# A spline of cubes becomes two sums of squares, in the spline stage of a four-layer kernel on eight cores

## What was changed

The input is normalised in place to `u`, centred on the middle knot. The cube of a clamp is its square times the clamp itself, which is `u` minus a knot, so the sum of cubes is written as `u` times one weighted sum of squares (weights `CB`, bank `PU`) plus another one (weights `CA`, bank `PF`). `cube` goes away. `add_up` sums each tile of squares twice, into two banks; `add_spline` multiplies `PU` plus a slope by `u` into `UB` and adds that to `PF` plus a level, four instructions a block in place of two. The knots that ScalarE clamps are now tiles 5 and 11 instead of 1, 4, 7 and 10. To make room for `PU`, the blocks of the first layer's rows and of the convolution go through a ring of three banks in place of four fixed ones, the addition `add_x1` is made by block, and the order of the work in `step` is changed on all three engines.

```diff
--- before.py
+++ after.py
...
+        self.CA, self.CB = pl.sb("ca", [128, KG, C]), pl.sb("cb", [128, KG, C])
+        self.f0, self.slope0 = pl.sb("f0", [128, 1]), pl.sb("slope0", [128, 1])
...
-                                                 1.0 if g == self.ACT_KNOT else -1.0, ALU.mult, ALU.mult))
-        self.link(dve, dve.tensor_scalar(self.minus_mid[:], mid, -1.0, None, ALU.mult))
+                self.link(dve, dve.tensor_scalar(self.CB[rows, g], self.ident[rows, rows], self.coef[rows, knot:knot + 1],
+                                                 1.0 if k < 2 else -1.0, ALU.mult, ALU.mult))
+                self.link(dve, dve.tensor_scalar(self.CA[rows, g], self.ident[rows, rows], self.coef[rows, knot:knot + 1],
+                                                 self.far[rows, g:g + 1], ALU.mult, ALU.mult))
 
...
-        TN = four[:, 2]
+        LEFT = four[:, 2]
...
-        PA = pl.ps("pa", 4 * 512)
+        PA = [pl.ps(f"pa{k}") for k in range(3)]
         PB = [pl.ps(f"pb{k}") for k in range(2)]
-        PF = pl.ps("pf")
+        PF, PU = pl.ps("pf"), pl.ps("pu")
...
-        CUT = range(keep.ACT_KNOT, TILES, KG)
+        CUT = (5, 11)
         CLAMPS = TILES - len(CUT)
 
-        def cube_made(eng, i, n):
-
-            eng.wait_ge(s_cube, TILES * i + n + 1)
+
+        BLOCKS = [("x1", 0), ("x1", 1), ("x1", 2), ("x3", 0), ("x1", 3), ("x3", 1), ("x3", 2), ("x3", 3)]
+
+        def block_use(kind, i, b):
+
+            return 4 * BLOCKS.index((kind, i)) + b
+
+        def block_bank(kind, i, b):
+
+            return PA[block_use(kind, i, b) % 3]
+
+        def block_free(eng, kind, i, b):
+
+            before = block_use(kind, i, b) - 3
+            if before >= 0:
+                (was, n), c = BLOCKS[before // 4], before % 4
+                eng.wait_ge(s_x1 if was == "x1" else s_x3, 4 * n + c + 1)
+
+        def squared(eng, i, n):
+
+            eng.wait_ge(s_q, TILES * i + n + 1)
...
-                    if n >= KG or not first(i):
-                        cube_made(act, i, n - KG)
+                    squared(act, i, n - 3)
...
-            def sides(i):
+            def sides(i, p):
 
                 act.wait_ge(s_tn, 2 * i + 2)
+                u = XT[p][:].rearrange("q w n -> q (w n)")
                 for half in range(2):
+                    if not first(i):
+                        copied(act, i - 1, half)
                     cols = slice(half * 1024, half * 1024 + 1024)
-                    act.activation(RIGHT[:, cols], TN[:, cols], ACT.Relu, bias=minus_mid[:]).then_inc(s_right, 1)
-                    act.wait_ge(s_right, 2 * i + half + 1)
-                    act.activation(TN[:, cols], TN[:, cols], ACT.Relu, bias=mid, scale=-1.0).then_inc(s_sides, 1)
+                    act.activation(RIGHT[:, cols], u[:, cols], ACT.Relu).then_inc(s_right, 1)
+                    act.activation(LEFT[:, cols], u[:, cols], ACT.Relu, scale=-1.0).then_inc(s_sides, 1)
 
             rows_back(0)
             turned(0, 0)
-            sides(0)
+            sides(0, 0)
             rows_back(1)
 
             def step(i, p, j):
                 for n in range(TILES):
                     square(i, n)
+                    if n in (1, 2, 3) and not first(i):
+                        after_conv(i - 1, 1 - p, j - 1 + p, {1: (0,), 2: (1, 2), 3: (3,)}[n])
+                    if n == 3 and not last(i):
+                        turned(i + 1, 1 - p)
+                    if n == 4 and later(i):
+                        rows3(i - 2)
+                    if n == 6 and not end(i):
+                        rows_back(i + 2)
                     if n == 8 and not last(i):
-                        sides(i + 1)
-                    if n == 2 and not last(i):
-                        turned(i + 1, 1 - p)
-                    if n == 5 and not first(i):
-                        after_conv(i - 1, 1 - p, j - 1 + p)
-                    if n == 6 and later(i):
-                        rows3(i - 2)
-                    if n == 8 and not end(i):
-                        rows_back(i + 2)
+                        sides(i + 1, 1 - p)
...
-            def add_x1(i, p, j):
-
-                dve.wait_ge(s_y, i + 1)
-                dve.wait_ge(x_in[p], 16 * (j + 1))
+            def add_x1(i, p, j, blocks):
+
+                if blocks[0] == 0:
+                    dve.wait_ge(x_in[p], 16 * (j + 1))
                 xg = X[p].rearrange("q (w o g) -> q g w o", o=4, g=8)
-                dve.tensor_tensor(xg, PA[:, :].rearrange("q (g w o) -> q g w o", g=8, o=4), xg,
-                                  ALU.add).then_inc(s_x1, 1)
+                for b in blocks:
+                    dve.wait_ge(s_y, 4 * i + b + 1)
+                    part = xg[:, 2 * b:2 * b + 2]
+                    dve.tensor_tensor(part, block_bank("x1", i, b)[:, :].rearrange("q (g w o) -> q g w o", g=2, o=4), part,
+                                      ALU.add).then_inc(s_x1, 1)
...
                 dve.wait_ge(s_rs1, i + 1)
-                if not first(i):
-                    copied(dve, i - 1, 0)
-                    copied(dve, i - 1, 1)
+                dve.tensor_tensor(dev1[:], ve1[:], rstd1[:], ALU.mult).then_inc(s_dev1, 1)
+                dve.wait_ge(s_dev1, i + 1)
+                dve.scalar_tensor_tensor(middle[:], dev1[:], mid, mean1[:], ALU.mult, ALU.add).then_inc(s_middle, 1)
+                dve.tensor_scalar(slope[p][:], dev1[:], slope0[:], None, ALU.subtract).then_inc(s_lines, 1)
+                dve.wait_ge(s_middle, i + 1)
+                dve.tensor_scalar(level[p][:], middle[:], f0[:], None, ALU.add).then_inc(s_lines, 1)
                 xi = XT[p][:].rearrange("q w (h d) -> q d w h", d=PAIR)
-                ti = TN.rearrange("q (w h d) -> q d w h", h=H, d=PAIR)
                 for d2 in range(PAIR):
-                    dve.tensor_scalar(ti[:, d2], xi[:, d2], mean1[:, d2:d2 + 1], rstd1[:, d2:d2 + 1],
+                    dve.tensor_scalar(xi[:, d2], xi[:, d2], middle[:, d2:d2 + 1], rstd1[:, d2:d2 + 1],
                                       ALU.subtract, ALU.mult).then_inc(s_tn, 1)
...
-                if n >= KG or not first(i):
-                    cube_made(dve, i, n - KG)
+                if n >= 3 or not first(i):
+                    squared(dve, i, n - 3)
                 dve.tensor_scalar(WK[n % 3], TT[:, b].rearrange("q w f -> q (w f)"), far[:, g:g + 1], 0.0,
                                   ALU.subtract, ALU.min).then_inc(s_w, 1)
 
-            def cube(i, n):
-
-                dve.wait_ge(s_q, TILES * i + n + 1)
-                q, w = QK[n % 4], WK[n % 3]
-                dve.tensor_tensor(q, w, q, ALU.mult).then_inc(s_cube, 1)
-
             def add_spline(i, p, b):
 
+                if b == 0:
+                    dve.wait_ge(s_lines, 2 * i + 2)
+                xi = XT[p][:, 4 * b:4 * b + 4].rearrange("q w (h d) -> q d w h", d=PAIR)
+                ui, fi = [t[:, :].rearrange("q (w h d) -> q d w h", h=H, d=PAIR) for t in (PU, PF)]
+                ub = UB[:].rearrange("q d (w h) -> q d w h", h=H)
+                dve.wait_ge(s_sumu, 4 * i + b + 1)
+                for d2 in range(PAIR):
+                    dve.scalar_tensor_tensor(ub[:, d2], ui[:, d2], slope[p][:, d2:d2 + 1], xi[:, d2], ALU.add,
+                                             ALU.mult).then_inc(s_ub, 1)
                 dve.wait_ge(s_sum, TILES * i + KG * b + KG)
-                xi = XT[p][:, 4 * b:4 * b + 4].rearrange("q w (h d) -> q d w h", d=PAIR)
-                fi = PF[:, :].rearrange("q (w h d) -> q d w h", h=H, d=PAIR)
                 for d2 in range(PAIR):
-                    dve.scalar_tensor_tensor(xi[:, d2], fi[:, d2], f0[:], xi[:, d2], ALU.add, ALU.add,
+                    dve.wait_ge(s_ub, 8 * i + 2 * b + d2 + 1)
+                    dve.scalar_tensor_tensor(xi[:, d2], fi[:, d2], level[p][:, d2:d2 + 1], ub[:, d2], ALU.add, ALU.add,
                                              accum_out=sum2[:, b, d2:d2 + 1]).then_inc(s_x2, 1)
...
-            add_x1(0, 0, 0)
+            add_x1(0, 0, 0, (0, 1, 2, 3))
             normalise(0, 0)
             deviations(0)
             variance1(0)
             scale_in(0, 0)
+            add_x1(1, 1, 0, (0, 1, 2, 3))
 
             def step(i, p, j):
                 q = 1 - p
-                clamp(i, 0)
-                clamp(i, 2)
-                if first(i):
-                    add_x1(1, 1, 0)
-                else:
+                for n in range(3):
+                    clamp(i, n)
+                if not first(i):
                     add_spline(i - 1, q, 3)
                 for n in range(TILES):
-                    cube(i, n)
-                    if n not in CUT and n < TILES - KG:
-                        clamp(i, n + KG)
+                    if n in (3, 6, 9):
+                        add_spline(i, p, n // KG - 1)
+                    if n + 3 < TILES and n + 3 not in CUT:
+                        clamp(i, n + 3)
                     if n == 0 and not first(i):
```

(128 more changed lines are left out.)

43 lines of the change are left out of this document (21 added, 22 removed).

## What the kernel has to compute

```python
def _L1_conv_ref(x, grid, W):
    bases = _spline_bases(x, grid, SPLINE_ORDER)          # 8 cubic B-splines on 12 knots
    return jnp.einsum('...ck,ck->...c', bases, W)

def _gn(v, G=16, eps=1e-5):
    g = v.reshape(B_, H_, W_, G, C_ // G)
    m = jnp.mean(g, axis=(1, 2, 4), keepdims=True)
    s = jnp.var(g, axis=(1, 2, 4), keepdims=True)
    return ((g - m) / jnp.sqrt(s + eps)).reshape(v.shape)

x = x + _L0_conv_ref(_gn(x), ...)      # spectral layer, 3-D
x = x + _L1_conv_ref(_gn(x), grid, W)  # spline
x = x + _L2_conv_ref(_gn(x), W, b)     # 3x3 convolution of signs
x = x + _L3_conv_ref(_gn(x), W)        # spectral layer, 2-D
```

## Where the time went without the edit

| | us |
|---|---|
| median of 3 runs | 1027.24 (1025.51 to 1030.58) |
| profiled execution, its own time | 1021.93 |
| profiled execution, span of the slowest core | 1019.9 |
| spans of the cores | 1000.3 to 1019.9 |
| granted clock, mean of a core | 0.805 to 0.814 |

### Profiler output for the unedited kernel

How to read it: one execution, slowest core, us unless ns; L and a number is a source line. 1 busy time by engine, 2 the same in 40 slices (tenths; PEclk the granted TensorE clock), 3 DMA queues, 4 the chain that set the end, 5 groups by cost and what they waited for, 6 DMA issues and landing times. The chain is left out here.

```text
span 1019.9 us, 16739 instructions; the slowest of 8 cores (1000.3 to 1019.9 us)
## 1 busy us (share of the span) xinstructions
PE 694.9 (68%) x6434; PEld 493.8 (48%) x6442; DVE 669.1 (66%) x1568; ACT 385.7 (38%) x673; POOL 174.7 (17%) x121
## 2 busy tenths in 40 slices
PE   3999999935844656656656653536767766688867
PEld 3999898933522333333333322422433524267756
DVE  5899798815852566665655642349999999944113
ACT  3787676812210111111111100248584876603111
POOL 2555454500100000000000000021013123020000
PEclk9999898977876777777777666666888877879879
DMA  8799999974999999999999992270817153541541
GB/s 274 208 289 272 310 306 312 275 213 148 337 309 348 337 334 334 352 337 327 348 341 332 343 338 86 75 216 17 200 43 165 42 135 76 153 146 59 152 125 82
DMA packets 69519, 231.90 MB, mean 227 GB/s; under 512 B 17888, under 2 KB 42336, under 8 KB 56000
## 3 DMA queue, kind: packets, MB, share of 16 engines
q1 hardware_dynamic: 65624, 223.62, 69.7%
q0 software_dynamic: 1152, 5.77, 1.6%
q10 hardware_dynamic: 2664, 1.44, 0.6%
HBM read 193.66 MB, written 19.92 MB: 209 GB/s over the span
## 5 line engine op out<-in xcount | busy, mean ns | idle before, releaser
L685 PE MATMUL B_pm<-L_w,B_sz 128*32 128x256 f32 x2016 | 179.7, 519 | 137.5 <-DMA L_w<-in_L_conv_w 132.3
L685 PEld LDWEIGHTS B_pm<-L_w,B_sz 128*32 128x32 f32 x2016 | 80.4, 142 | 219.2 <-issue 103.6
L637 DVE TENSOR_TENSOR B_cross<-B_pm,L_diag 128x1024 f32<-128x1024 f32 x64 | 78.4, 1225 | 147.2 <-PE B_pm L685 146.2
L602 ACT ACTIVATE B_sz<-B_pd 32x256 f32<-32x256 f32 x128 | 47.9, 374 | 223.0 <-PE B_pd L666 220.3
L500 PE MATMUL A_ph<-A_fh,A_xn 128*128 128x68 f32 x1024 | 131.3, 284 | 0.0
L500 PEld LDWEIGHTS A_ph<-A_fh,A_xn 128*128 128x128 f32 x1024 | 129.2, 202 | 2.6
L1660 PE MATMUL C_pf<-C_cube,K_cw 128*32 128x512 f32 x384 | 66.6, 777 | 46.5 <-DVE C_cube L1447 30.2
L1447 DVE TENSOR_TENSOR C_cube<-C_wk,C_cube 128x2048 f32<-128x2048 f32 x32 | 82.2, 2597 | 0.0
L642 DVE TENSOR_REDUCE B_r<-B_cross 128x128 f32<-128x1024 f32 x64 | 78.1, 1220 | 2.2
L594 POOL COPY B_t<-L_modes 128x1024 f32<-128x1024 f32 x15 | 15.6, 1042 | 322.3 <-PE B_pd L666 322.3
L511 PE MATMUL A_pz<-A_rows,A_fw 128*128 128x272 f32 x256 | 70.4, 421 | 0.5 <-ACT A_rows L367 0.5
(11 more groups left out here) (160 smaller groups left out, 1119.3 us busy)
## 6 DMA issues: line engine op xcount, KB each, us to landing
L_w<-in_L_conv_w SPq DMA_DIRECT2D x58, 2048.0 KB, 27.7
L_once<-in_x SPq DMA_DIRECT2D x14, 1024.0 KB, 10.0
L_w<-in_x SPq DMA_DIRECT2D x12, 1024.0 KB, 13.0
L_w<-in_L_conv_w SPq DMA_DIRECT2D x20, 512.0 KB, 9.5
C_copies<-C_four SPq DMA_DIRECT2D x64, 128.0 KB, 2.3
spectra<-A_z SPq DMA_DIRECT2D x126, 64.0 KB, 6.3
C_copies<-C_right SPq DMA_DIRECT2D x52, 128.0 KB, 2.3
A_x<-in_x SPq DMA_DIRECT2D x6, 1024.0 KB, 13.0
```

What stands on the lines that cost most here:

```text
L602: return act.activation(dst, src, ACT.Copy)
L637: dve.tensor_tensor(cross[:], P_m[half][:, :].rearrange("p (n b) -> p n b", b=8), l0.diag[:].unsqueeze(1).broadcast_to([128, 128, 8]), ALU ...
L685: ins = pe.matmul(P_m[half][kg * 32:kg * 32 + 32, at:at + 256], SZ[kw % 2][:, 2 * half + k2, hh * 4 + kg, 2 * s:2 * s + 2] .rearrange("p r ...
```

## On the chip

The edit saved 1.6% of the run time.

The changed kernel takes 1009.88 us (median of 4 runs, 1009.09 to 1013.84) against 1028.53 us of the kernel before (median of 4): a ratio of 0.9843, 95% interval 0.9817 to 0.9870. The medians are 18.6 us apart (0.982), by the ratio it is 16 us, and by its interval 13 to 19 us.

What follows compares the result with a forecast made beforehand. The prediction took TensorE, with doubled sums, as the new bound after VectorE. Full periods 10 us less, the first period 6 and 3 ahead of it made about 19 us less: 1008 us, range 984 to 1031.

Steps and rivals of the forecast that it cites:

- VectorE was the bound, and the products that make the cubes leave it: Spline periods of 57 us: VectorE, busy 54.92 to 56.69 us, loses 27 to 35 us of cubes and falls to about 35.
- The first period gains 6 us: First spline period, which has little TensorE work: another 6 us less.
- 3 us ahead of the first period: Before the first period: 3 us less, as the images' second addition (3.8 us) no longer stands behind the first clamps.
- The bound moves to TensorE: Three full spline periods: every tile of squares summed twice makes TensorE the bound, at 51, 54 and 54 us, not 57.
- TensorE was forecast to be busy: TensorE per period: 50 us in the second, 55 to 57 later at clock 0.77 to 0.86; about 48 at 2.4 GHz.
- The case named against the forecast: Clock near 0.8, in-order waits add 8 us to TensorE's 56: periods 62 to 64 us, kernel about 1038; slower: chance 0.13.
- Two of the forecast's sums: TensorE's second period, 50 us with the 16.7 us of sums doubled; and three full periods together 10 us less.
- ScalarE, forecast near 37 us a period: Spline periods: ScalarE loses two of its four clamps of 1.99 us and stays near 37 us.
- 4 to 7 us of waits in order put on TensorE: Spline periods: TensorE still waits in order for the additions between blocks, the statistics and the signs, 4 to 7 us.

## Review

### Why the prediction was right in its time and wrong in its reason

The prediction gave 1008 us, in a range of 984 to 1031, and the changed kernel took 1009.88. Its steps were not all right, and the close figure is luck.

**VectorE was the bound, and the products that make the cubes leave it: right.** Before, VectorE was busy for 54.9 to 56.7 us of periods of 57 us; after, for 33 to 35 us, as forecast (about 35). This is the main cause of the measured gain. With the cubes put back into the changed kernel it took 1070 to 1073 us against 1019.3 us of the kernel before, and the kernel before without its cubes took 0.957 of its time, 43 us less.

**The first period gains 6 us: right, 7.1.** It has no convolution of the pair before it.

**3 us ahead of the first period, since the second addition of the images no longer stands behind the first clamps: the size is right, the place is not.** The stretch from the first backward matmul to the first square is 2.6 us shorter, but the first square had always started ahead of that addition. The traces show the first addition, made by blocks while TensorE still computes the later ones: from the start of its matmuls to its end it took 9.4 us before and 7.6 us after, 1.8 of the 2.6 us.

**The bound moves to TensorE, whose doubled sums make the full periods (those with a convolution beside the spline) 51 to 54 us: wrong.** The second and third are 54.6 and 56.8 us, and with the second sum left out they are 54.4 and 56.7 us. That sum costs 8 us of the kernel in all, in the new order as in the old (0.9768 to 0.9843, and 0.9574 to 0.9659). TensorE was forecast to be busy for 50 us of the second period and 55 to 57 of the later ones, or 48 at a high clock; it was busy for 43.4, 48.3 and 49.7 us of the three, at a granted clock of 0.88 to 0.94. In the third period that clock is 0.79 with one sum and 0.94 with two. In the old order without cubes the third period with two sums took 49.7 us at a clock of 1.00, so TensorE's load does not make it 56.8. The case named against the forecast, a clock that stays near 0.8 and periods of 62 to 64 us, did not come.

Two of the forecast's sums do not fit its own terms. The 37.6 us of TensorE's second period and 16.7 more for the doubled sums make 54 us, and 50 only if every added tile takes the 1.06 us of the high clock; and full periods of 51, 54 and 54 us in place of 57 are 12 us less, where it took 10. ScalarE, forecast near 37 us a period, was busy for 31 to 36.

**What holds the full periods is the ring of three banks and the order of work that comes with it.** `PU`, the second sum, needs a bank of accumulation memory, and with it all eight are in use: three in the ring, two for transposes, `PU`, `PF` and the statistics. The Trainium skill gives that number, eight banks in each partition, in "PSUM — Partial Sum Buffer", section "PSUM: the matmul accumulator"; the traces do not show the size of the memory. With three banks, the fourth block of the convolution can't be turned back until ScalarE has emptied the first. So the emptying (L1307 below) moved from behind the square (L1322) of tile 5 to behind those of tiles 1 to 3, where the convolution is not done, since it waits for the signs, and these for the last block of the spline before. ScalarE runs in order and its next squares stand behind that wait. In the changed kernel, from the second period's tile 0 on (start us, us, the idle time before and what ended it):

```profile
730.60 1.91 ACT L1322 ACTIVATE C_cube<-C_four 128x2048 f32<-128x2048 f32 x1 [4.16 <-DVE C_four L1472]
732.42 1.90 ACT L1322 ACTIVATE C_cube<-C_wk 128x2048 f32<-128x2048 f32 x1
740.77 0.60 ACT L1307 ACTIVATE C_x<-C_pa 128x512 f32<-128x512 f32 x1 [6.46 <-remote]
741.26 1.90 ACT L1322 ACTIVATE C_cube<-C_wk 128x2048 f32<-128x2048 f32 x1
744.01 0.60 ACT L1307 ACTIVATE C_x<-C_pa 128x512 f32<-128x512 f32 x1 [0.84 <-PE C_pa L1639]
745.28 0.60 ACT L1307 ACTIVATE C_x<-C_pa 128x512 f32<-128x512 f32 x1 [0.68 <-PE C_pa L1639]
745.78 1.90 ACT L1322 ACTIVATE C_cube<-C_four 128x2048 f32<-128x2048 f32 x1
749.43 0.60 ACT L1307 ACTIVATE C_x<-C_pa 128x512 f32<-128x512 f32 x1 [1.75 <-PE C_pa L1639]
```

and in the kernel before, where all four blocks are emptied (L1281) ahead of the square of tile 6 without a wait:

```profile
749.31 2.04 ACT L1281 ACTIVATE C_x<-C_pa 128x512 f32<-128x512 f32 x4
751.42 1.91 ACT L1297 ACTIVATE C_cube<-C_four 128x2048 f32<-128x2048 f32 x1
```

The kernel before without its cubes and with the sums made twice has the old order and the changed kernel's matmuls. Its second period starts so (tile 0; tiles 1 and 2; tile 3; tiles 4 and 5; the emptying, L1280):

```profile
722.46 1.91 ACT L1296 ACTIVATE C_cube<-C_four 128x2048 f32<-128x2048 f32 x1 [3.72 <-DVE C_four L1439]
726.29 3.71 ACT L1296 ACTIVATE C_cube<-C_wk 128x2048 f32<-128x2048 f32 x2
732.42 1.90 ACT L1296 ACTIVATE C_cube<-C_four 128x2048 f32<-128x2048 f32 x1
736.24 3.71 ACT L1296 ACTIVATE C_cube<-C_wk 128x2048 f32<-128x2048 f32 x2
739.86 2.04 ACT L1280 ACTIVATE C_x<-C_pa 128x512 f32<-128x512 f32 x4
```

The square of tile 2 starts 10.7 us after that of tile 0 in the changed kernel, and that of tile 4 21.6 us; here it is 5.7 and 13.8 us. The lag of 8 us at tile 4 is nearly all of the 8.4 us by which the second period is longer (54.7 and 46.3 us on these cores), and in the third period it is 6.8 of 7.0 us (medians: 20.4 and 13.6 us at tile 4, 56.8 and 49.7 us in all). With one sum, the freed bank back in the ring and the old order, the new algebra's vector work in place, the kernel took 0.9528 of the time before, against 0.9768 with three banks and one sum: 24 us. That is no slower than the kernel before without its cubes (0.9574), so the new algebra's additions and clamps cost nothing that shows here.

**So the time came out by two misses that cancel.** The forecast took 10 us off the full periods and nothing off the end. Measured, the second and third period lost 3.9 us and the fourth period's squares took 4.6 us longer, so that nothing was gained there; but from the last square on the changed kernel is 8.7 us shorter. That too comes with the cubes: this end takes 122 us in the kernel before without cubes, 131 us in the kernel before, and 130 us in the changed kernel with the cubes put back. In steps between ratios, the cubes give 43 us (to 0.9574), the second sum takes back 8 (to 0.9659), and ring and order some 19 (to 0.9843), which leaves 16. The last step is what remains, and no run of its own; with one sum, ring and order measured 24. The forecast had only the load of the engines, with 4 to 7 us of waits in order put on TensorE; the waits that lengthen the full periods were mostly ScalarE's.

**What stays open.** The run with four banks moved the ring and the whole order together; how much of the 24 us another order could win back with three banks was tried only with an earlier turn, which lost (0.9908). That ScalarE's early wait is the largest part rests on the starts of the squares, not on a run that moves it alone. It is not all: in the first period, which has no convolution to empty, ring and order cost 6 us as well (42.6 and 36.4 us with one sum), of which ScalarE waited 5 us for the first layer's rows and for the centring of the next pair. The changed kernel and the runs beside it were timed on different chips. With six of each sixteen replicating copies moved to GpSimd's queue the kernel took 1.002 of the time before, but that also held back GpSimd's own work, so the share of the copies at the end of a period is not settled.

### What to carry to other kernels

When work leaves the engine that sets the pace, do not take the next busiest engine for the new bound: ask what the new scheme takes beside engine time, here one bank of accumulation memory, and which in-order engine must now free such a buffer earlier than its contents are ready. Compare the starts of one kind of instruction inside a period, between two kernels: the tile at which the lag appears names the wait. And test the new bound by taking its work away, even where the profile's chain names it: here TensorE had 17% of the span on the chain, and half of the sums could go without moving a full period.

### What the runs showed of the hardware

A large operation of GpSimd and one of VectorE that reads two tensors hold each other up, and a tiny one of GpSimd is held. The root of 128x2 took 0.69 to 0.72 us alone and 3.47 us beside a cube, which kept its 2.28 us; beside a clamp of 1.28 us, which reads one tensor, it took 1.67. Two cubes that take 2.28 us each took 9.06 us together beside GpSimd's centring. GpSimd's groups of the channel root, in the trace before and in the changed one (duration ns min/median/max), and the two engines side by side before:

```profile
L1196 POOL TENSOR_TENSOR C_rs_ch<-C_ve_ch,C_mhalf x4: 691/3471/3475, 658.7 to 812.3; 128x2 f32<-128x2 f32 x4
...
835.75 9.06 DVE L1447 TENSOR_TENSOR C_cube<-C_wk,C_cube 128x2048 f32<-128x2048 f32 x2
835.97 6.70 POOL L105 TENSOR_TENSOR C_xn<-C_x,C_mu 128x2048 f32<-128x2048 f32 x1 [20.18 <-DVE C_sq L133]
```

```profile
L1222 POOL TENSOR_TENSOR C_rs_ch<-C_ve_ch,C_mhalf x4: 691/705/1670, 665.4 to 821.5; 128x2 f32<-128x2 f32 x4
```

The Trainium skill, "SBUF — State Buffer", section "SBUF: two separate sides", describes the port pair that the two engines share as "an **exclusive lock**, not a bandwidth split", taken by a VectorE operation with two inputs in SBUF against a GpSimd operation that reads SBUF. The durations above agree with a whole wait rather than a share: one cube, the centring at its 4.8 us without cubes, and the other cube, one after another, make 9.4 us, and the two cubes took 9.06. Without the cubes the centring falls from 6.6 to 4.8 us (means of 3), which the prediction did not count.

The other surprise is the clock. With 48 tiles of sums made twice the kernel took only 8 us more, and the granted clock rose with them: in the third period of the changed kernel from 0.79 with one sum to 0.94 with two, and in the old order without cubes from 0.86 to 1.00. That the higher clock is why the sums cost so little is not shown by itself, since TensorE's load does not set these periods.
